# Where the steps of the experts stand among the mLSTM pieces in the last slots of a decoder layer

## The diff under test

In slots 131 to 157 the steps move within the slot: on TensorE ahead of `a`, on ScalarE between `w0` and `w1`, on VectorE between `d0` and `d1`. GpSimd keeps its order. In these slots `places`, which waits for a count that TensorE makes in `a` of the same slot, moves from `d0` to `d1`. Nothing is computed otherwise.

```diff
+def drains(n):
+    return FIRST_STEP_SLOT < n < ALL_SLOTS - 1
...
 # ScalarE
+            def steps(n):
+                for i in steps_after(n):
+                    if i == 0:
+                        take_x(0)
+                        take_x(1)
+                    step(i)
+                    for c in sums_at(i, 4):
+                        output_norm(c)
...
                 w0(n)
...
+                if drains(n):
+                    steps(n)
                 w1(n)
...
-                for i in steps_after(n):
...
+                if not drains(n):
+                    steps(n)
 # VectorE
-                    if k == 9:
+                    if k == 9 and not drains(n):
                         places(j - 1)
...
+                    if k == 9 and drains(n):
+                        places(j - 1)
                     if k == 9:
                         place_numbers(j - 1)
...
                 d0(n)
...
+                if drains(n):
+                    steps(n)
                 d1(n)
...
-                for i in steps_after(n):
...
+                if not drains(n):
+                    steps(n)
 # TensorE
+                if drains(n):
+                    steps(n)
                 a(n)
...
-                for i in steps_after(n):
...
+                if not drains(n):
+                    steps(n)
```

More of the change, by code:

```diff
@@ L1569, in d2, with steps @@
                         shares(j - 1)
+            def steps(n):
+                for i in steps_after(n):
+                    if i == 0:
+                        lower_x(0)
+                        lower_x(1)
+                    step(i)
+                    if i == LIST_STEP:
+                        take_lists(1)
+                    for c in sums_at(i, 0):
+                        add_second(c)
+                    for c in sums_at(i, 1):
+                        add_y2(c)
+                    for c in sums_at(i, 2):
+                        sum_stats(c)
             for i, (cols, own) in enumerate(w_cols(0)):
@@ L1929, in step, with steps @@
                     transpose_act(i - 1)
+            def steps(n):
+                for i in steps_after(n):
+                    if i == 0:
+                        pe.wait_ge(S["bias_step"], 6)
+                        pe.wait_ge(S["masked_done"], QH * SLOTS)
+                        pe.wait_ge(S["ew_ready"], 2 * (E - 1))
+                        pe.wait_ge(S["vector_ew_ready"], 2)
+                        transpose_rows(0)
+                        transpose_rows(1)
+                    step(i)
+                    if i == LIST_STEP:
+                        transpose_lists(1)
             def a(n):
```

## The program it belongs to

```python
x = _layernorm(x + _L0_attn_ref(x, wq, wkv, wo, bo))
x = _layernorm(x + _L0_xattn_ref(x, ctx_1024, ctx_1024, w_igate, ...))   # mLSTM
x = _layernorm(x + _L0_ffn_ref(x, router_weight, router_bias, ...))      # experts
...
# mLSTM, per head, s x s
log_D = log_fg_matrix + ig[..., None, :]
max_log_D = jnp.max(log_D, axis=-1, keepdims=True)
C = qk * jnp.exp(log_D - max_log_D)
normalizer = jnp.maximum(jnp.abs(C.sum(axis=-1, keepdims=True)), jnp.exp(-max_log_D))
hst = jnp.einsum('bhst,bhtd->bhsd', C / (normalizer + eps), vh)      # then a norm per head
...
# experts
scores = jax.nn.softmax(flat @ router_weight.T + router_bias, axis=-1)
topk_vals, topk_idx = jax.lax.top_k(scores, 2)
gu = jnp.einsum('th,ehf->tef', flat, gate_up_proj) + gate_up_bias
gate = jnp.minimum(gu[..., :I], LIMIT)
up = jnp.clip(gu[..., I:], -LIMIT, LIMIT)
act = (up + 1.0) * gate * jax.nn.sigmoid(gate * ALPHA)
down = jnp.einsum('tei,eih->teh', act, down_proj) + down_bias
out = jnp.einsum('teh,te->th', down, w)
```

## Where the time went without the edit

| what | value |
|---|---|
| time, median of 3 runs | 1188.1 us (1185.4 to 1190.8) |
| profiled execution, own time | 1189.6 us |
| its span in the profile | 1187.5 us |
| TensorE matmul busy | 1010.0 us (85%) |
| VectorE busy | 824.8 us (69%) |
| ScalarE busy | 655.5 us (55%) |
| GpSimd busy | 504.9 us (43%) |
| granted TensorE clock, mean | 0.947 of full speed |
| TensorE busy in 100 to 800 us | 640.6 of 700 us, clock 0.98 |
| TensorE busy in 800 to 880 us | 57.7 of 80 us, clock 0.84 |
| TensorE busy in 940 to 960 us | 11.9 of 20 us, clock 0.87 |
| TensorE busy in 1000 to 1020 us | 12.4 of 20 us, clock 0.74 |
| TensorE busy in 1060 to 1080 us | 20.0 of 20 us, clock 1.00 |

### Profiler output for the unedited kernel

The page is one execution under the profiler, slowest core; times in us unless marked ns, Lnnn a source line. Parts: engine busy times, 40 slices in busy tenths (PEclk is TensorE's granted clock), DMA queues, the critical chain, the costliest instruction groups (busy, mean ns, idle before and its releaser), DMA issues.

```text
span 1187.5 us, 24166 instructions
## 1 busy us (share of the span) xinstructions
PE 1010.0 (85%) x7400; PEld 829.1 (70%) x7400; DVE 824.8 (69%) x3265; ACT 655.5 (55%) x2251; POOL 504.9 (43%) x640
## 2 busy tenths in 40 slices
PE   6899999999899999989999989746787867899870
PEld 4788877777687777778777777634576756687650
DVE  6567677768668777876876886874465737478782
ACT  1566666676576676667667667623433433344442
POOL 6300012513331650461442364375557746566762
PEclk9999999999999999999999999877988989799995
DMA  6000101120310311211121012221122122226663
GB/s 194 12 1 19 56 10 37 46 73 11 53 55 20 55 50 42 55 40 61 24 59 46 11 63 81 90 51 54 63 80 63 54 78 56 75 84 216 206 195 129
DMA packets 74275, 79.19 MB, mean 67 GB/s; under 512 B 23772, under 2 KB 62849, under 8 KB 74154
## 3 DMA queue, kind: packets, MB, share of 16 engines
q1 hardware_dynamic: 64458, 57.06, 17.0%
q0 software_dynamic: 9696, 20.61, 6.0%
HBM read 58.62 MB, written 19.02 MB: 65 GB/s over the span
## 4 chain that ended last, share of the span: by engine, by line
PE 49%; DVE 17%; POOL 14%; ACT 8%; issue 8%; DMA 2%; another core or an unknown queue 1%; DVEq 0%; ACTq 0%; POOLq 0%; SPq 0%
PE proj_bank L1654 11%; PE proj_bank L1666 5%; PE acc L1891 5%; PE acc L1706 4%; PE prob_bank L1718 4%; PE score_bank L1680 4%; PE prob_bank L1690 4%; POOL pair_table L733 3%; POOL pair_out L775 2%; DVE big L1151 2%; POOL big L770 2%; ACT big L864 1%; PE proj_bank L1916 1%; PE prob_bank L1916 1%; DVE big L1127 1%
## 5 line engine op out<-in xcount | busy, mean ns | idle before, releaser
L1654 PE MATMUL proj_bank<-wx 128*128 128x512 f32 x768 | 217.3, 419 | 15.0 <-ACT big L850 11.4
L864 ACT ACTIVATE big<-big,neg_max 128x128 f32<-128x128 f32 x512 | 198.5, 392 | 25.8 <-DVE neg_max L1131 25.6
L1654 PEld LDWEIGHTS proj_bank<-wx 128*128 128x128 f32 x768 | 137.9, 193 | 55.6 <-ACT big L850 15.5
L843 ACT ACTIVATE big<-proj_bank 128x512 f32<-128x512 f32 x128 | 76.1, 595 | 149.7 <-PE proj_bank L1654 146.8
L701 POOL TENSOR_SCALAR_AFFINE_SELECT early<-early 128x512 f32<-128x512 f32 x32 | 21.8, 682 | 282.8 <-ACT early L900 282.7
L1151 DVE COPY big<-prob_bank 128x512 f32<-128x512 f32 x128 | 88.0, 687 | 56.9 <-PE prob_bank L1690 50.2
L1127 DVE CUSTOM_DVE_ANT_0 big<-score_bank,mask 128x128 f32<-128x128 f32 x512 | 117.6, 284 | 7.3 <-issue 7.0
L775 POOL DMA_INDIRECT pair_out<-big,output_of x78 | 82.2, 1053 | 89.9 <-ACT big L1014 81.9
L1666 PE MATMUL proj_bank<-wx 128*128 128x256 f32 x726 | 113.4, 293 | 2.8 <-ACT big L843 2.8
L996 ACT ACTIVATE eT_hi<-score_bank 128x256 fp32r<-128x256 f32 x78 | 29.9, 383 | 144.1 <-PE score_bank L1880 143.6
L1666 PEld LDWEIGHTS proj_bank<-wx 128*128 128x128 f32 x726 | 96.4, 193 | 9.4 <-ACT big L843 4.1
(11 more groups left out here) (278 smaller groups left out, 2356.5 us busy)
## 6 DMA issues: line engine op xcount, KB each, us to landing
early<-maxima SPq DMA_DIRECT2D x32, 256.0 KB
early<-pair_out SPq DMA_DIRECT2D x16, 512.0 KB, 6.9
big<-in_x_dram SPq DMA_DIRECT2D x8, 512.0 KB
x_res<-in_x_dram SPq DMA_DIRECT2D x8, 512.0 KB, 4.0
x_res<-in_ctx_dram SPq DMA_DIRECT2D x8, 512.0 KB, 3.6
early<-in_ctx_dram SPq DMA_DIRECT2D x32, 128.0 KB, 2.7
y_rows<-early SPq DMA_DIRECT2D x8, 512.0 KB, 3.4
early<-y_rows SPq DMA_DIRECT2D x8, 512.0 KB, 5.8
```

What stands on the lines that cost most here:

```text
L864: act.activation(probs[:, k, h, :], probs[:, k, h, :], ACT.Exp, bias=neg_max[:, k, h:h + 1], scale=ATT_SCALE, accum_out=row_sum[:, k, h:h ...
L1654: last = pe.matmul(proj_bank[:], w[q][:, c, col:col + P], xT_[:, c, :], start=(k == 0), stop=(k == 3 * KC - 1))
```

## On the chip

Run time went down by 1.4%.

With the change the kernel took 1171.6 us (median of 4 runs, 1167.7 to 1173.1) against 1186.8 us (median of 4 runs, 1183.6 to 1190.8) before: ratio 0.9864, 95% interval 0.9840 to 0.9889. A second comparison gave 1170.6 against 1187.1 us, ratio 0.9871 (0.9846 to 0.9896). The profiled execution took 1172.8 us with a span of 1170.8 us; TensorE's matmuls were busy for 1008.7 us (86%), VectorE 824.0, ScalarE 655.1, GpSimd 505.6 us, all within 2 us of before, and the mean granted clock was 0.941 of full speed against 0.947. So the same work is done at nearly the same pace with less idle time.

The account below looks back on a forecast made before the run. No engine was the bound where the change acts, but a chain through TensorE, ScalarE, VectorE and GpSimd. A 16 us gain less 5 us of costs meant 11 to 12 us less: 1176.5 us, range 1161 to 1195 us.

Parts of the forecast that it names:

- The gain: TensorE's and VectorE's waits in slots 131 to 157: about half of at most 32 us would be saved, 16 us.
- the late places: Places behind VectorE's steps: GpSimd's list stores start later, the last ending in the 6.34 us DMA; perhaps 2 us lost.
- the largest log: Group 7's log, taken in d0, waits for a transpose TensorE now makes behind its steps; about 2.9 us lost.
- the waits that TensorE's steps now cover: TensorE's waits for ScalarE and VectorE before mLSTM pieces, if shorter than a step or two, should vanish: 20.1 us.
- the 110 us at the pace of two neighbouring steps: 38 steps on the chain at 2.9 us apart would take 110 us; they were said to take nearly twice that.
- 32 us of listed waits: Upper limit of the saving: TensorE's 20.1 us of short waits plus VectorE's 12.0 us for the masked decays.
- the two longest: TensorE's waits of 8.1 and 7.5 us: GpSimd, whose order stays, is behind them, so only about half was counted.
- The stretch that goes through GpSimd: Between 885 and 928 us the chain runs mostly through GpSimd; a reason to count on only about half the waits.
- The strongest way to end slower: GpSimd's order binds, hidden waits only move; places and largest log cost four steps, 11.6 us, giving 1200 us; slower 0.20.

## Review

### Why the prediction was right, and which of its terms were not

The time forecast was 1176.5 us, the time measured 1171.6 us: the direction and the mechanism held. The gain and the cost of the late places were put too small and the cost of the largest log too large, and these errors cancel in part: that the sum came within 5 us is partly luck.

**The main cause: the waits that TensorE's steps now cover.** The reasoning was that TensorE idles in front of mLSTM pieces whose inputs another engine makes in the same slot, and that one or two steps put ahead of a piece cover that. TensorE's waits in front of mLSTM pieces fell from 34.0 to 4.8 us, while its waits inside the steps rose from 4.7 to 15.3; the net, 18.6 us, is nearly all that the stretch gained: it took 185.7 us from step 0 to step 38 before (1.7 times the 110 us at the pace of two neighbouring steps, where the forecast read nearly twice) and 165.7 after. With TensorE's steps put back behind its pieces in all slots but one, and the places (where a group's tokens go in the experts' list) taken early again, the kernel was 2.2% slower than before it all (1217.8 against 1191.0 us); with TensorE's steps first and the other engines' old order in 20 of 27 slots it was 11.5 us faster than before (1179.5 against 1191.0 us), about seven tenths of the gain. So TensorE's place decides. The middle place on ScalarE and VectorE shortens TensorE's wait for VectorE's part of a step (10.3 us where it was mostly missing, 1.7 with it), which fits the rest of the gain. In seven of the eleven slots with two steps it was kept, because there TensorE's second step waits for it in the program; no run leaves it out everywhere.

**The gain was put at 16 us; it was 20.** The steps' lead, by which they run ahead of the kernel before, counted from step 0, is 20.1 us at step 38. Half of 32 us of listed waits was the estimate, because the two longest seemed to hang on GpSimd. They do, but a wait need not become shorter to cost nothing: the layer norm still waits 4.84 us for GpSimd, and TensorE fills the time with a step, so that its wait for the norm went from 8.10 to 1.53 us. Besides, TensorE's listed waits were 20.1 of 34.0 us in front of such pieces.

**The stretch that goes through GpSimd.** That 885 to 928 us would give little was right: from step 15 to step 22 the steps took 37.6 us before and 39.7 after, with GpSimd busy for 30.3 of 38 and 30.8 of 39 us. GpSimd's order did not take back all that came ahead of it, though: with the change in slots 131 to 141 alone the steps led by 14.6 us at step 15 and GpSimd by 9.7 us at its first list store of that slot, and from the next step on to slot 157 the lead stayed at about 10.0 us. So the stretch passed on what GpSimd itself was ahead, and took back what the steps had beyond that. The strongest way to end slower had GpSimd's order bind the stretch so that the hidden waits only change their place, and it failed at this step.

**The late places were put at 2 us; they cost 4 to 7.** The places now come behind VectorE's two steps of slot 157. GpSimd stands still for 5.0 us in front of the stores to the list, and its lead falls there from 20.1 to 15.4 us. The forecast had the last list store's DMA hold the blocks of the second part; the trace shows blocks of the first part held already, because their rows are fetched on GpSimd between and behind these stores: TensorE waits 10.7 us for such rows in slot 158, against 6.6 us before and 3.3 us with slot 157 put back. Of the 20.1 us that the steps are ahead at the end of slot 157, 16.1 are left at step 41. With slot 157 alone put back the kernel took 1163.5 us, the whole change 1170.6 us beside it; about 4 us of these 7.1 show in the traces behind step 0, and the rest is open. In slot 141 GpSimd waits another 1.7 us for the places of group 6, which no run puts back alone.

**The largest log was put at 2.9 us; no cost showed.** This piece of the mLSTM of group 7 stands on VectorE ahead of the steps and needs a transpose that TensorE now makes behind its own. VectorE waits 2.3 us for it, once, and the lead grows from 10.4 to 12.5 us between step 10 and step 12, the slots around that wait.

So 20 less 4 to 7 stands where 16 less 5 was forecast; 15.2 and 16.5 us were measured in the two comparisons. Of the 16.1 us ahead at step 41, 14.4 are left at the last step; what takes these 1.7 us is not shown.

### What to carry to other kernels

Where two streams of work share in-order engines, put on the engine that stands still the stream that is ready in front of the piece that waits, and move the other engines so that they feed it: the new order on two engines, mostly without the third, was 2.2% slower here, with it 1.3% faster. Then look for the one piece whose result leaves the stretch, a list, a count, a store that a later part waits for, and leave it ahead of the filling work: one slot of 27 held 4 to 7 us here. Where one engine holds a stretch, ask how far that engine itself is ahead when it begins: here GpSimd's 9.7 us came through, and the rest of the steps' 14.6 us did not.

### What the runs showed that was not expected

The part that is the same in all kernels does not take the same time in each profile: step 0, behind 130 unchanged slots, began between 803.1 us (whole change without slot 157) and 814.0 us (TensorE's steps last), which is as much as most of the differences here. Counting from the last common instruction removes that; medians of several runs are needed for the rest.

The list's way through the DMA takes nearly the same time in most of the kernels, however late or early it begins: GpSimd waits 6.3 us for its stores before and 6.1 to 6.7 us in five of the others. In two it waits 7.7 us, with TensorE's steps first and the others mostly last, and with slots 142 to 157 alone; why is open.
